# Attention products of two key tiles in a row, side work in the steps between

**Trace summary.** One profiled execution on the slowest core, in us unless ns is written; L12 is line 12 of the kernel. 1 busy time (PEld: TensorE's weight loads), 2 busy tenths in 40 slices (PEclk: granted clock), 3 DMA queues, 4 the chain that ended last, 5 costly groups with the idle time before them and its releaser, 6 DMA issues.

```text
span 345.0 us, 6144 instructions; the slowest of 8 cores (338.2 to 345.0 us)
## 1 busy us (share of the span) xinstructions
PE 324.4 (94%) x2006; PEld 202.8 (59%) x2006; DVE 276.6 (80%) x512; ACT 253.6 (74%) x396; POOL 162.7 (47%) x368
## 2 busy tenths in 40 slices
PE   0699989999999999999999999999999999999896
PEld 0466868656665566666655655655566564544562
DVE  1765686999898988988999999999998996565732
ACT  1143498978879888788888798889988887641682
POOL 2690500563683674445765646634443535552300
PEclk9999699999999999999999999999999999998999
DMA  6966760406008271160242803406231040000023
GB/s 174 303 228 142 177 141 5 92 2 139 16 4 188 58 159 40 33 153 18 46 105 51 182 18 79 105 20 152 48 77 30 4 94 16 7 11 11 3 74 110
DMA packets 14096, 28.59 MB, mean 83 GB/s; under 512 B 4176, under 2 KB 8944, under 8 KB 13936
## 3 DMA queue, kind: packets, MB, share of 16 engines
q1 hardware_dynamic: 13776, 27.68, 32.5%
q10 hardware_dynamic: 288, 0.52, 0.7%
HBM read 6.08 MB, written 1.57 MB: 22 GB/s over the span
## 4 chain that ended last, share of the span: by engine, by line
PE 84%; DVE 6%; ACT 4%; DMA 3%; issue 3%; POOL 0%; SPq 0%; DVEq 0%; POOLq 0%
PE ps L909 17%; PE ps L956 14%; PE ps L928 12%; PE ps L890 11%; PE ps L824 6%; PE ps L832 4%; PE ps L758 4%; DVE attn L1182 3%; DMA y<-x 3%; PE ps L857 2%; ACT neg_s L683 2%; PE ps L1015 2%; DVE neg_s L1171 2%; PE ps L1027 2%; PE ps L1041 2%
## 5 line engine op out<-in xcount | busy, mean ns | idle before, releaser
L683 ACT ACTIVATE neg_s<-neg_s,neg_max 128x1024 f32<-128x1024 f32 x96 | 110.6, 1152 | 36.8 <-DVE neg_s L1171 36.2
L1171 DVE TENSOR_SCALAR_CACHE_REDUCE neg_s<-ps 128x1024 f32<-128x1024 f32 x96 | 116.7, 1219 | 20.3 <-PE ps L890 18.5
L1182 DVE CUSTOM_DVE_ANT_0 attn<-ps,attn 128x1024 f32<-128x1024 f32 x96 | 116.9, 1218 | 11.6 <-ACT attn L667 8.2
L667 ACT ACTIVATE attn<-ps 128x1024 f32<-128x1024 f32 x96 | 97.2, 1012 | 8.8 <-PE ps L909 8.1
L532 POOL TENSOR_TENSOR crec<-csum,minus_one 128x1 f32<-128x1 f32 x96 | 52.6, 548 | 81.4 <-DVE csum L1182 81.3
L928 PE MATMUL ps<-gb_st,ga_st 96*128 96x512 f32 x192 | 71.3, 452 | 1.6 <-DVE csum L1182 1.5
L909 PE MATMUL ps<-q_st,k_st 98*128 98x512 f32 x192 | 70.4, 448 | 0.1
L956 PE MATMUL ps<-attn,vc 128*32 128x256 f32 x768 | 61.1, 391 | 0.2 <-POOL vc L541 0.2
L890 PE MATMUL ps<-k_st,q_st 96*128 96x512 f32 x186 | 60.8, 408 | 0.1
L909 PEld LDWEIGHTS ps<-q_st,k_st 98*128 98x128 f32 x192 | 28.5, 188 | 39.6 <-issue 27.2
L890 PEld LDWEIGHTS ps<-k_st,q_st 96*128 96x128 f32 x186 | 34.9, 192 | 8.4 <-DVE neg_s L1171 0.6
(11 more groups left out here) (116 smaller groups left out, 349.1 us busy)
## 6 DMA issues: line engine op xcount, KB each, us to landing
q_st<-q_hi SPq DMA_DIRECT2D x24, 128.0 KB, 2.3
k_st<-k_hi SPq DMA_DIRECT2D x24, 128.0 KB, 2.4
ga_st<-g_hi SPq DMA_DIRECT2D x24, 128.0 KB, 2.3
gb_st<-g_hi SPq DMA_DIRECT2D x24, 128.0 KB, 2.3
y<-x SPq DMA_DIRECT2D x4, 384.0 KB, 9.8
q_st<-q_lo SPq DMA_DIRECT2D x12, 128.0 KB, 2.3
k_st<-k_lo SPq DMA_DIRECT2D x12, 128.0 KB, 2.4
ga_st<-g_lo SPq DMA_DIRECT2D x12, 128.0 KB, 2.3
```

The lines of the kernel that those rows point to most:

```text
L667: act.activation(attn[:, j % RING, :], wide(st_bank(j)), ACT.Exp).then_inc(st_exp, 1)
L683: act.activation(neg_s[:, s % COPIES, :], neg_s[:, s % COPIES, :], ACT.Exp, bias=neg_max[:, s:s + 1], scale=-1.0, accum_out=row_sum[:, s:s ...
L1171: dve.tensor_scalar(neg_s[:, s % COPIES, :], wide(s_bank(s)), -1.0, 3.4e38, ALU.mult, ALU.min, accum_out=neg_max[:, s:s + 1]).then_inc(s_m ...
L1182: dve.tensor_tensor_reduce(a, wide(gg_bank(j)), a, 1.0, 1e-8, ALU.mult, ALU.add, csum[:, j:j + 1]).then_inc(a_ok, 1)
```

**Timings so far.**

| | before |
|---|---|
| median of 3 runs | 346.42 us (346.29 to 346.98) |
| profiled execution: time / span | 346.81 / 345.0 us |
| PE busy | 324.4 us (94%) |
| DVE busy | 276.6 us (80%) |
| ACT busy | 253.6 us (74%) |
| POOL busy | 162.7 us (47%) |
| chain that ended last: PE / DVE / ACT | 84% / 6% / 4% |
| PE busy in 60 to 100 us | 39.71 us, granted clock 1.00 |
| PE busy in 140 to 180 us | 39.67 us, granted clock 1.00 |

**Computes.**

```python
attn = softmax(einsum('bhnd,bhmd->bhnm', q, k) * scale)
gw = softmax(einsum('bhnd,hmd->bhnm', q, gp) / t)          # 20 groups
group_weight = einsum('bhnm,bhkm->bhnk', gw, gw)
attn = attn * group_weight
attn = attn / (attn.sum(axis=2, keepdims=True) + 1e-08)    # over the queries
out = einsum('bhnm,bhmd->bhnd', attn, v)
```

**Change tried.** In steps with even j the attention products of tiles j-4 and j-3 stand ahead of the group weights of j; in steps with odd j there is none. The pieces of side work, except the transpositions of the log-sums, move to the steps between (even s), where most stand directly behind the group weights and ahead of the transposed scores; early on, the queries of the next group come ahead of the second half of the first values. The steps of the group weights' softmax move with their logits.

```diff
@@ -34,6 +34,9 @@
 
 AV_LAG = 3
 
+
+AV_RUN = 2
+
 RING, COPIES, VALUES, G_SLOTS = 6, 3, 4, 2
 
 AV_PARTS = P // HEAD_DIM
@@ -73,29 +76,39 @@
     return tuple(first + i * steps // pieces for i in range(pieces))
 
 
+def every_other(first, steps, pieces=6):
+
+    return tuple(first + 2 * (i * steps // pieces) for i in range(pieces))
+
+
+def is_early(s):
+
+    return LAG < s < DRAIN + LAG and s % AV_RUN == 0 and (s - 1) % TT != 1
+
+
 
 
 SIDE = [
-    ("v", 0, 0, over(0, 3)), ("g", 0, 0, (3,)), ("g", 0, 1, (4,)), ("v", 0, 1, over(5, 3)),
-    ("lse", 0, 0, (8,)), ("q", 1, 0, over(8, 4)), ("m", 0, 0, (11,)), ("q", 1, 1, over(12, 4)), ("logit", 1, 0, (16,)), ("lse", 1, 0, (17,)),
-    ("logit", 1, 1, (18,)), ("k", 1, 0, over(19, 3)), ("k", 1, 1, over(22, 3)), ("lse", 2, 0, (25,)),
-    ("v", 1, 0, over(26, 4)), ("g", 1, 0, (30,)), ("g", 1, 1, (32,)), ("lse", 3, 0, (33,)),
-    ("v", 1, 1, over(34, 4)), ("q", 2, 0, over(38, 3)), ("lse", 4, 0, (41,)),
-    ("q", 2, 1, over(42, 4)), ("k", 2, 0, over(46, 3)), ("lse", 5, 0, (49,)),
-    ("k", 2, 1, over(50, 4)), ("logit", 2, 0, (54,)), ("logit", 2, 1, (56,)), ("lse", 6, 0, (57,)),
-    ("v", 2, 0, over(58, 6)), ("g", 2, 0, (64,)), ("lse", 7, 0, (65,)), ("g", 2, 1, (66,)),
-    ("v", 2, 1, over(67, 6)), ("lse", 8, 0, (73,)),
-    ("proj", 0, 0, (74, 75)), ("proj", 0, 1, (76, 77)), ("proj", 0, 2, (78, 79)), ("lse", 9, 0, (81,)),
-    ("proj", 0, 3, (82, 83)), ("proj", 1, 4, over(84, 2, 4)), ("proj", 1, 5, over(86, 3, 4)), ("lse", 10, 0, (89,)),
-    ("proj", 1, 6, over(90, 3, 4)), ("proj", 1, 7, over(93, 3, 4)), ("lse", 11, 0, (97,)),
-    ("proj", 2, 0, (99, 100)), ("proj", 2, 1, (101, 102)),
+    ("v", 0, 0, over(0, 3)), ("g", 0, 0, (3,)), ("g", 0, 1, (4,)), ("q", 1, 0, over(5, 3)),
+    ("lse", 0, 0, (8,)), ("q", 1, 1, over(8, 4)), ("logit", 1, 0, (12,)), ("m", 0, 0, (13,)), ("v", 0, 1, over(14, 2)), ("logit", 1, 1, (16,)),
+    ("lse", 1, 0, (17,)), ("k", 1, 0, every_other(18, 2)), ("k", 1, 1, every_other(22, 2)), ("lse", 2, 0, (25,)),
+    ("v", 1, 0, every_other(26, 3)), ("g", 1, 0, (32,)), ("lse", 3, 0, (33,)), ("g", 1, 1, (34,)),
+    ("v", 1, 1, every_other(36, 3)), ("lse", 4, 0, (41,)), ("q", 2, 0, every_other(42, 2)),
+    ("q", 2, 1, every_other(46, 2)), ("lse", 5, 0, (49,)), ("k", 2, 0, every_other(50, 2)),
+    ("k", 2, 1, every_other(54, 2)), ("lse", 6, 0, (57,)), ("logit", 2, 0, (58,)), ("logit", 2, 1, (60,)),
+    ("v", 2, 0, every_other(62, 2)), ("lse", 7, 0, (65,)), ("g", 2, 0, (66,)), ("g", 2, 1, (68,)),
+    ("v", 2, 1, every_other(70, 2)), ("lse", 8, 0, (73,)),
+    ("proj", 0, 0, (74, 74)), ("proj", 0, 1, (76, 76)), ("proj", 0, 2, (78, 78)), ("proj", 0, 3, (80, 80)), ("lse", 9, 0, (81,)),
+    ("proj", 1, 4, (82, 82, 84, 84)), ("proj", 1, 5, (86, 86, 88, 88)), ("lse", 10, 0, (89,)),
+    ("proj", 1, 6, (90, 90, 92, 92)), ("proj", 1, 7, (94, 94, 96, 96)), ("lse", 11, 0, (97,)),
+    ("proj", 2, 0, (100, 100)), ("proj", 2, 1, (104, 104)),
 ]
 
 CENTRE_AT = 7
 
 X_PART_AT, X_PART_STEPS = 18, 7
 
-GW_EXP, GW_SUM, GW_NORM = (0, 20, 58), (1, 21, 59), (2, 22, 60)
+GW_EXP, GW_SUM, GW_NORM = (0, 18, 62), (1, 19, 63), (2, 20, 64)
 
 FILL_TURNS = 6
 
@@ -957,20 +970,27 @@
                                    attn[:, j % RING, c * AV_W:(c + 1) * AV_W], start=(m == 0), stop=(m == TT - 1))
                 mm.then_inc(av_mm, 1)
 
+            def side_work(s):
+                for turn, (what, g, part, at) in enumerate(SIDE):
+                    for piece, its_step in enumerate(at):
+                        if its_step == s:
+                            side(turn, what, g, part, piece, len(at))
+
             for s in range(STEPS):
                 j = s - LAG
+                if 0 <= j - AV_LAG < TILES and (j - AV_LAG) % AV_RUN == AV_RUN - 1:
+                    for i in range(AV_RUN):
+                        weigh_values(j - AV_LAG - AV_RUN + 1 + i)
                 if 0 <= j < TILES:
                     group_weights(j)
-                if 0 <= j - AV_LAG < TILES:
-                    weigh_values(j - AV_LAG)
+                if is_early(s):
+                    side_work(s)
                 if 0 <= j + 1 < TILES:
                     transposed(j + 1)
                 for tile in s_at(s):
                     scores(tile)
-                for turn, (what, g, part, at) in enumerate(SIDE):
-                    for piece, its_step in enumerate(at):
-                        if its_step == s:
-                            side(turn, what, g, part, piece, len(at))
+                if not is_early(s):
+                    side_work(s)
 
             def project(t):
 
```

**Forecast.** TensorE was taken to bound the kernel where the change acts; 346.4 us - 10 (switches saved) + 18 (waits for VectorE) = 354 us, with a microsecond or two possibly given back; predicted 353 us, range 340 to 359.

**After the run.** The edit cost 5.5% of the run time.

The change made the kernel slower: 366.23 us median against 346.38 us, ratio 1.0553 (95% interval 1.0502 to 1.0604).

A forecast was written before the change was run, and what follows sets the result against it.

The forecast's parts named there:

- TensorE bounds the kernel and one switch less per pair saves 10 us: Attention products: two in succession take 1.07 us, one alone 0.64; 0.21 us saved a pair, about 47 pairs, some 10 us.
- The multiplication gates the next group weights 2.2 us after the last: Group weights of tile j+1 need the bank VectorE frees by multiplying tile j: 2.2 us from one to the next at least.
- In the gap TensorE has 1.64 us of work, and waits some 0.5 us, 18 us in all: Behind a pair, only group weights, transposed scores and scores: TensorE waits about 41 times while scores run, 18 us after log-sum filling.
- The transposition of the log-sums fills 3 us of it: In TensorE's waits behind the pairs, the log-sum transposition was to fill about 3 us.
- The last tiles gain and lose the same: Steps after the last scores: saved switches and added waits were to be about the same.
- The moved side work can give back a microsecond or two: In the filling steps, the moved side work could give a microsecond or two back.
- The path by which it would have ended faster: VectorE gets group weights sooner, or switches cost more: wait 0.1 us a pair, kernel ends at 340 us; faster 0.33.

**Why the prediction was right in its direction and too small.**

The main cause of the measured outcome: with a pair of attention products ahead of the group weights of every second tile, TensorE has only transposed scores and scores left until the next group weights (this stretch is called the gap below). At its own pace that is 1.51 us from group weights to group weights, but the next ones need the bank that VectorE gives back only after multiplying, 2.17 us after the first. TensorE loses about 0.66 us, 39 times while scores still run; its waits for this multiplication rose from 1.5 to 20.1 us by the profile. Two kernels show it: with the pair put behind the group weights the changed kernel takes 352.5 us, with the early side work put ahead of the group weights, so in the gap, 352.7 us, each 13 us less than the 365.5 us of the change by its ratio.

- *TensorE bounds the kernel and one switch less per pair saves 10 us.* Right. By the starts of matmuls two single attention products lengthened their steps by 1.34 us, a pair does by 1.09: 9.8 us over the 39 pairs. TensorE's busy time fell by 5.5 us. The switch saved is worth less where the pair stands behind side work, as with the pairs alone in the kernel before (355.4 to 356.0 us).
- *The multiplication gates the next group weights 2.2 us after the last.* Right: 2.17 us in every gap shown.
- *In the gap TensorE has 1.64 us of work, and waits some 0.5 us, 18 us in all.* The step that failed, by its size: the cost of the waits was taken too small. The sum took 0.57 us from group weights to transposed scores, 0.57 to scores and 0.50 to group weights, the paces beside an attention product. Measured were 0.57, 0.47 and 0.47. The wait is 0.66 us and not 0.5. This term of the sum came out as 39 x 0.66 = 25.7 us where 18 us were forecast; some 5 us of this miss are the size of the wait, the rest is the next point. Some 3.9 us come back, since transposed scores to scores take 0.47 us in the gap and took 0.57 before.
- *The transposition of the log-sums fills 3 us of it.* Wrong. With it in the gap, scores to group weights still take 1.14 us (238.27 to 239.41), and without it 1.13 us: it fits into the gap, and shortens it by nothing. The group weights start when VectorE has multiplied, with it or without, and TensorE hardly saves anything elsewhere: before the change too, scores to group weights with this product between them took 0.50 us.
- *The last tiles gain and lose the same.* Wrong: from the last scores on it is 3.2 us more. Two of these tiles take 3.84 us where they took 3.42: with no scores in the step, the 2.17 us through VectorE leave more of TensorE idle than the pair saves.
- *The moved side work can give back a microsecond or two.* Wrong in sign. With the side work moved and the attention products left single the kernel takes 362.9 us, since side work ahead of scores starves VectorE of scores and then makes the group weights wait for reading and multiplication together, 3.10 us from scores to group weights. With the same side work behind the scores it takes 349.4 to 350.7 us. In the change as it stands this second loop, through scores and their reading, is hidden: the pair between scores and group weights gives VectorE the time to read, and with the side work put behind the scores the kernel with pairs takes 371.8 to 374.9 us, not less. What does show is the new filling around the first tiles: the changed kernel is 3.6 us behind at the group weights of tile 6 (of 96, counted from 0), 3.2 us of it since tile 1, before the waits in the gap count.

These parts add up to -9.8 - 3.9 + 25.7 + 3.2 (the first tiles) + 3.2 (the last) = 18.4 us, where the span grew by 17.2 us.

Filling the gap alone didn't bring the kernel under 346 us, and the starts show where the rest lies. With the early side work in the gap it is 6.6 us behind at tile 6, then 3.7 us faster than the kernel before until tile 83, and loses again in the last tiles, where nothing fills the gap. With the pair behind the group weights it is 3.0 us behind at tile 6, and loses more later, with 23 waits of 8.5 us in all at the group weights.

The path by which it would have ended faster, a wait of 0.1 us per pair, did not come up: the loop read from one row, 2.2 us, held in every gap shown.

The Trainium skill, "TensorE: Matmul & The Clock Gate", Step-by-step: what each phase is for, states that "The MATMULs themselves stay in program order"; only weight loads are pulled ahead. The trace agrees: 12 matmuls of side work, for which the profile lists no wait of their own, started at 233.87 us behind the gated group weights of 233.31 us, though TensorE could have gone on from 232.65 us (the scores at 232.18 and the usual 0.47 us). The Trainium skill, "Perfetto Trace Analysis", Optimization Strategy, says that a gap which comes back the same on the engine that should be saturated can mean too few PSUM buffers for the next tile. The trace fits with it, 40 waits of 0.5 us each in the mean by the profile at the one pair of banks of the group weights; what a second pair would give, no run here shows.

**What to carry to other kernels.**

Where an engine works in program order and hands a buffer back and forth with another, add up what stands between two uses of that buffer, start to start, and compare it with the round trip; a step that is full on average doesn't help if the work is on the wrong side of the gate. Do this for every loop that runs through the other engine, also for the one through the instruction ahead of it in its order (here scores, reading, multiplication, group weights): moving filler to close one can open the other. And time the parts of a change alone: here each was worse than before, and neither number could be had from the whole. Where a time stays unexplained, compare the starts of two kernels tile by tile: here that showed a loss around the first tiles which no list of waits named.

**What was not expected of the hardware.**

Two successive sets of narrow attention products (8 recorded matmuls each) cost 1.00 us to the next product's start where one costs 0.57 us, so the second adds 0.43 us; the switch into them takes 0.10 us more behind group weights (0.67 us) than behind scores (0.56 to 0.57 us), so where a switch stands matters as well as how many there are. Behind side work it is dearer still: the same piece of six 128x256 matmuls took 1.39 us to the attention products (pairs with the side work behind the scores) and 1.11 us to the group weights (single attention products, side work behind the scores), and a piece of four 128x208 matmuls 0.80 and 0.56 us. A small transposition of 8 columns of weights behind scores left the start of the next group weights almost at the pace without it: 0.50 us from scores to group weights (115.79, 116.29) in the kernel before, where 0.47 us is the pace without it in the changed kernels.
